# One of four mask penalties computed by ScalarE as a square instead of by VectorE as a comparison

## The edit

ScalarE, right behind its conversion of the adjacency, computes the penalty of edge type 1 from the 32-bit adjacency as (ROOT * adj - ROOT)^2, which is 0 for adj = 1 and at least 2^56 elsewhere. VectorE makes the other three, now positive (2^56). TensorE multiplies all four by minus the identity. The next load of the adjacency waits for the square instead of for the conversion, and TensorE waits for the square as well before it adds the penalties.

```diff
-    NEG_INF = -9e15
+    ROOT = 2.0 ** 28
+    SQUARES = 1
...
+        shift = sb("shift", [P, SQUARES])
...
             def load_adj(g):
-                wait(sp, s_adjb, g - 1)
+                wait(sp, s_squares, g - 1)
...
+            for k in range(SQUARES):
+                nc.gpsimd.memset(shift[:, k:k + 1], -ROOT * (k + 1)).then_inc(s_const, 1)
...
                     nc.scalar.activation(adjb, adjt[:, s % 2, :], ACT.Copy).then_inc(s_adjb, 1)
+                    wait(act, s_S, s - 1)
+                    for k in range(SQUARES):
+                        last = nc.scalar.activation(pen[:, s % 2, k, :], adjt[:, s % 2, :], ACT.Square,
+                                                    scale=ROOT, bias=shift[:, k:k + 1])
+                    last.then_inc(s_squares, 1)
...
-                v.tensor_copy(identb[:, :], ident[:, :]).then_inc(s_base, 1)
+                v.tensor_scalar(minusb[:, :], ident[:, :], -1.0, None, ALU.mult).then_inc(s_base, 1)
...
-                    for k in range(K):
-                        last = v.tensor_scalar(pen[:, s % 2, k, :], adjb, float(k + 1), NEG_INF / SLOPE,
+                    for k in range(SQUARES, K):
+                        last = v.tensor_scalar(pen[:, s % 2, k, :], adjb, float(k + 1), ROOT * ROOT,
                                                ALU.not_equal, ALU.mult)
...
                     pe.wait_ge(s_pen, g + 1)
+                    pe.wait_ge(s_squares, g + 1)
                     for t in range(T):
-                        last = mm(psS[:, t, :], identb[:, :], pen[:, g % 2, :, t * D:(t + 1) * D],
+                        last = mm(psS[:, t, :], minusb[:, :], pen[:, g % 2, :, t * D:(t + 1) * D],
                                   start=False, stop=True)
```

More of the change, by code:

```diff
@@ L101, in gnn_then_moe @@
         pen = late[:, (K + 6) * C:(2 * K + 6) * C].bitcast(bf16).rearrange("p (q k c) -> p q k c", q=2, k=K)
-        identb = sb("identb", [P, P], bf16)
+        minusb = sb("minusb", [P, P], bf16)
         stats = sb("stats", [P, 2, 2, T, 3])
@@ L235, in gnn_then_moe @@
         s_pen = sem("s_pen")
+        s_squares = sem("s_squares")
         s_sel = sem("s_sel")
@@ L295, in gnn_then_moe @@
         s_z = [sem(f"s_z{i}") for i in range(S)]
-        CONSTS = 10
+        CONSTS = 11
         AT = 2 * T * E
```

## The computation

```python
def gnn(hidden, adj, a0, a1, a2, a3):            # hidden = layernorm(x), 128 graphs of 128 nodes, D = 128
    def edge_score(a):
        s = jnp.einsum('bid,bjd->bij', hidden * a, hidden)
        return jax.nn.leaky_relu(s, 0.2)
    e0, e1, e2, e3 = (edge_score(a) for a in (a0, a1, a2, a3))
    alpha = jnp.where(adj == 1, e0, -9e15)
    alpha = jnp.where(adj == 2, e1, alpha)
    alpha = jnp.where(adj == 3, e2, alpha)
    alpha = jnp.where(adj == 4, e3, alpha)
    return jnp.matmul(jax.nn.softmax(alpha, axis=-1), hidden)

x = x + gnn(layernorm(x), adj, a0, a1, a2, a3)
x = x + moe(layernorm(x), ...)     # 16 experts, top 2, hidden 256: not touched by the change
```

## Where the time went without the edit

| | |
|---|---|
| time, median of 3 (lowest to highest) | 766.11 us (765.59 to 768.0) |
| the profiled execution: time, span | 766.92 us, 764.7 us |
| PE busy (span) | 689.2 us, 90% |
| DVE busy | 517.7 us, 68% |
| ACT busy | 384.9 us, 50% |
| POOL busy | 530.3 us, 69% |
| granted TensorE clock, mean | 0.976 |

### Its profile

One profiled execution on the slowest core, in us unless ns is written; L12 is line 12 of the kernel. 1 busy time (PEld: TensorE's weight loads), 2 busy tenths in 40 slices (PEclk: granted clock), 3 DMA queues, 4 the chain that ended last, 5 costly groups with the idle time before them and its releaser, 6 DMA issues.

```text
span 764.7 us, 17656 instructions
## 1 busy us (share of the span) xinstructions
PE 689.2 (90%) x4422; PEld 563.4 (74%) x4423; DVE 517.7 (68%) x1770; ACT 384.9 (50%) x947; POOL 530.3 (69%) x668
## 2 busy tenths in 40 slices
PE   4788888888888889679999999999999999999991
PEld 2455555555555556569999999999898999999991
DVE  3889999999999999766655665655444444444441
ACT  5888888888888885233333333333233333333330
POOL 4245888788788787677777766766676666666663
PEclk9999999999999999679999999999999999999996
DMA  6233444453322211086999987675798877788730
GB/s 177 65 97 112 125 126 128 128 134 92 93 90 85 84 48 34 22 251 190 278 313 309 290 260 233 219 250 168 234 306 262 245 224 223 234 251 248 230 111 0
DMA packets 127460, 133.26 MB, mean 174 GB/s; under 512 B 16362, under 2 KB 98545, under 8 KB 127378
## 3 DMA queue, kind: packets, MB, share of 16 engines
q1 hardware_dynamic: 107008, 94.66, 42.0%
q0 software_dynamic: 15616, 34.38, 13.2%
q10 hardware_dynamic: 4754, 3.25, 1.4%
HBM read 52.28 MB, written 41.19 MB: 122 GB/s over the span
## 4 chain that ended last, share of the span: by engine, by line
PE 54%; ACT 21%; issue 13%; POOL 8%; DVE 1%; DMA 0%; POOLq 0%; ACTq 0%; DVEq 0%
PE psS L1124 25%; PE bank L1148 12%; ACT late L628 9%; POOL out_dram L593 8%; ACT late L636 6%; PE bank L1040 5%; ACT h L645 4%; PE bank L1071 4%; PE bank L1138 3%; ACT probT L653 2%; PE bank L995 2%; PE psS L1012 1%; PE bank L1059 1%; DMA X<-in_x_dram 0%; ACT hT L626 0%
## 5 line engine op out<-in xcount | busy, mean ns | idle before, releaser
L1124 PE MATMUL psS<-xT,late 128*128 128x256 f32 (+1 forms) x1280 | 246.7, 340 | 2.1 <-ACT xT L671 1.5
L964 DVE TENSOR_TENSOR hid<-silu,psS 128x512 f32<-128x512 f32 x144 | 99.0, 688 | 169.8 <-PE psS L1124 167.3
L1124 PEld LDWEIGHTS psS<-xT,late 128*128 128x128 f32 x1280 | 199.4, 192 | 18.7 <-issue 1.8
L593 POOL DMA_INDIRECT out_dram<-xin x144 | 141.5, 982 | 67.5 <-issue 61.2
L667 ACT ACTIVATE silu<-psS 128x512 f32<-128x512 f32 x144 | 86.0, 597 | 200.6 <-PE psS L1124 192.4
L581 POOL DMA_INDIRECT second_list<-xin x144 | 142.9, 992 | 53.4 <-issue 49.5
L569 POOL DMA_INDIRECT first_list<-stage,slot x128 | 133.0, 1039 | 50.1 <-issue 36.6
L1148 PE MATMUL bank<-wts,hid 128*128 (+1 forms) x1152 | 152.5, 275 | 0.7 <-issue 0.7
L1148 PEld LDWEIGHTS bank<-wts,hid 128*128 128x128 f32 x1152 | 140.0, 192 | 1.2 <-issue 1.2
L1012 PE MATMUL psS<-late,hT 128*128 128x512 f32 x256 | 117.6, 602 | 2.9 <-ACT late L628 2.8
L977 DVE SCALAR_TENSOR_TENSOR xin<-bank,xin 128x128 f32<-128x128 f32 x288 | 87.3, 344 | 29.1 <-PE bank L1148 27.9
(11 more groups left out here) (154 smaller groups left out, 806.4 us busy)
## 6 DMA issues: line engine op xcount, KB each, us to landing
late<-wts SPq DMA_DIRECT2D x160, 256.0 KB, 3.2
xin<-second_list SPq DMA_DIRECT2D x48, 262.0 KB
X<-in_x_dram SPq DMA_DIRECT2D x32, 256.0 KB, 3.0
late<-in_adj_dram SPq DMA_DIRECT2D x32, 256.0 KB, 3.4
xin<-first_list SPq DMA_DIRECT2D x48, 134.0 KB
xin<-second_list SPq DMA_DIRECT2D x48, 131.0 KB
wts<-in_L_ffn_w_dram SPq DMA_DIRECT2D x48, 128.0 KB
xin<-first_list SPq DMA_DIRECT2D x48, 67.0 KB
```

The costliest lines, as they stand in the source:

```text
L593: pool.indirect_dma_start(out_rows[:, :], bass.IndirectOffsetOnAxis(ap=xin[:, u, k, DEST:DEST + 1].bitcast(i32), axis=0), xin[:, u, k, 0:D ...
L964: v.tensor_tensor(hid[:, w, :], silu[:, w, :], psU[w], ALU.mult).then_inc(s_hid[u % TURNS], 1)
L1124: last = mm(out[:, c * W2 + rows.start:c * W2 + rows.stop], at[:, half * H + c * P:half * H + (c + 1) * P], xT[:, w, rows], start=True, st ...
```

## Timing with the edit

The kernel needs nearly the same time, 0.29% more.

The changed kernel takes 769.07 us (median of 18 runs, 766.74 to 770.96), the kernel before 767.19 us (18 runs, 765.59 to 768.0). The ratio is 1.0029 with a 95% interval of 1.0019 to 1.0038. It is slower by about 2 us, against a forecast of no change.

What follows compares the result with a forecast made beforehand. A ScalarE-TensorE ring was taken to bound the first stage; VectorE's 7 us saving becomes waiting, the square fits idle time, and 0 to 0.5 us is added: 766.2 us predicted, range 764.4 to 767.8 us.

Steps and rivals of the forecast that it cites:

- a ring of waits between ScalarE and TensorE: First stage, 32 steps: transposed h, scaled copies, Exps, transposed probabilities and TensorE's products set a plain step at 8.97 us, unchanged.
- the square fits into ScalarE's idle time: First stage, before the transposed h: the added pass, 0.63 us alone or about 0.5 us behind another, fits 1.53 us idle.
- VectorE's saving, one penalty of four: First stage: 0.22 us a step less on VectorE, about 7 us over 32 steps, outside the ring, becoming longer waiting.
- 0 to 0.5 us for the start and the unfilled steps: The sum of the change's costs, mostly one more constant at the start and the first, unfilled step.
- a reload of ScalarE's function table: First stage, between square and Exps: over 1.5 us added twice a step, 48 us in all, time about 814 us.
- TensorE's work is unchanged: First stage: the change was taken to leave TensorE's work as it was, with no cost put down for it.

## Review

### Why the prediction was wrong

**The main cause.** The change put one more wait into each of 32 steps of TensorE's program, 32 instructions. They cost nothing where they stand: the first stage's step is 8.97 us with and without them. But the program is fetched by DMA in packets of 16 KB, and 32 instructions more bring a later fetch forward from 537.2 to 535.4 us. There it runs together with the last scatter of the first expert round (GpSimd's write of a tile's finished rows to computed places) for which SyncE waits before it loads the second round's rows. One of that scatter's 32 pieces landed 1.79 us after the other 31. The load went out at 538.82 us instead of 537.22, TensorE stood idle for 1.27 us, and then ran at half of its clock for 3.4 us. In the profiled executions TensorE loses 3.08 us there, and the spans differ by 3.1 us. In all five kernels traced (before, changed, and three variants), a pair of scatters during which a fetch began had its last piece over 1 us behind the others in 37 of 67 cases, and without a fetch in 2 of 319. The changed kernel with those 32 waits taken out, and every square left in, measured 766.8 us against 766.91 for the kernel before (ratio 0.9996, 0.9987 to 1.0005). The kernel before with 32 redundant waits put in, and no square, measured 769.2 us (1.0025, 1.0016 to 1.0034), nearly the loss of the change (1.0029). With 128 more instructions instead of 32 the fetch began at 531.6 us, ahead of that scatter's first signal, and the time was 767.06 us (1.0002, 0.9993 to 1.0011).

**Right: a ring of waits between ScalarE and TensorE sets the first stage's step, and the change doesn't lengthen it.** A plain step was 8.97 us before and is 8.97 us now.

**Right: the square fits into ScalarE's idle time.** It was priced at 0.63 us, as the conversion beside it, and takes 0.73 us. It begins 0.52 us behind the conversion (166.99 - 166.47). The idle time before the transposed h fell by 0.61 us, from 1.53 to 0.92 us, where 0.5 us had been forecast. With 0.9 us left the difference didn't matter.

**Right: VectorE's saving, one penalty of four, is worth nothing.** VectorE's wait for the gate's product grew from 7.5 to 13.0 us over 25 steps, and its busy time fell by 6.7 us over the span, near the 7 us forecast.

**Right: 0 to 0.5 us for the start and the unfilled steps.** The second stage begins 0.3 us later. The added constant is no part of it: up to 16 us the two chains of waits agree to 0.01 us. Early in the first stage the chain of the changed kernel does go through the conversion (L620) and the square (L623) to the transposed h (L636):

```profile
21.40 0.52 ACT late L620
21.91 0.61 ACT late L623
22.52 0.49 ACT hT L636
```

Before, the same start of the transposed h was at 22.20 us, so this accounts for it. In the trace of the changed kernel with the 32 waits taken out the second stage begins 0.6 us later than before (330.19 against 329.58), yet its median isn't longer (ratio 0.9996, at most 1.0005, which is 0.4 us). So in the time 0.3 us are neither shown nor excluded.

**Didn't happen: a reload of ScalarE's function table.** That was named as the strongest way to slower, at 814 us. The traces before and after both have two such loads of 1.28 us, at the start and at the passage to the experts, and none between the 32 squares and the Exps. The Trainium skill, ScalarE: Activation LUTs, section Table sets: the hidden batching unit, says that cheap functions such as copy and identity stand in every set. It doesn't name the square there; the trace shows that the square needs no load beside the Exp either.

**Wrong: "TensorE's work is unchanged".** This is the step that failed, together with what the sum left out by it: nothing at all was put down for the second stage, where about 2 us were lost. The products are the same, but the program isn't: it has 32 more wait instructions. The prediction looked at the new wait only for its time in the ring. It ended its account with the first stage, as the diff touches nothing behind it, and took the second stage's 440 us as fixed. That stage has a place with no slack, the passage between the rounds, where the next load waits for the last signal of one pair of scatters. The range of 764.4 to 767.8 us left no room for a move of 2 us there, while the runs of the kernel before alone spread over 2.4 us.

**What stays open.** The profiled execution lost 3.08 us at the passage, and the median lost about 2 us. The runs of the changed kernel spread wider (766.74 to 770.96 us) than those of the kernel before, so presumably not every execution meets the fetch in the same way, but there is a trace of only one. A fetch that meets a scatter doesn't always hold a piece back either: 30 of the 67 pairs of scatters show no gap of over 1 us. Which of the 16 DMA engines carries the fetch isn't in the trace either, so that the late piece lay behind it on the same engine is an inference from the times and not shown.

### What to carry to other kernels

A change that saves time on an engine that itself waits, and pays in another engine's idle time, is worth nothing; one row for each shows it. What it does besides is then all that is left: here 32 waits that another wait already covered, and leaving them out brings the time back to that of the kernel before, not below it. When a change moves the time by a few tenths of a per cent, find the place in the trace where the two kernels part before blaming the lines of the diff; a place that waits for the last landing of one DMA can be far away, and the cheap test is to add instructions that do nothing.

### What the runs showed of the hardware

- The length of an engine's program moves the time of stages that weren't touched. 32 more TensorE instructions, all of them waits in a stage that doesn't get slower, made the time 1.0025 times as long; 128 more, 1.0002 times, which is no change clear of the noise.
- TensorE's instructions come in DMA packets of 16 KB (36 of them in each trace), which took 0.9 to 1.6 us each in this part of the traces. The Trainium skill, Runtime: NRT & Kernel Launch, section Terms, says that the instruction memory is refilled in blocks of 16 KB; the packets in these traces have that size.
- Such a fetch can hold back one of another transfer's 32 pieces, at the passage by 1.8 us in two profiles of five. Over all five, the last piece came more than 1 us behind the others in 37 of 67 pairs of scatters that a fetch met, and in 2 of 319 that none met.
- An idle time of 1.2 to 1.3 us of TensorE, at the end of a stretch in which it also waited 0.34 us, was followed by a stretch at half of the clock, 3.4 us long. Between 540 and 546 us the mean granted clock was 0.72 in both kernels with the late piece, and 1.00 in the three without, where the idle times at this place were 0.34 and 0.58 us.
- ScalarE's square from int32 to bf16 with a bias from memory took 0.73 us over 128x512; the plain conversion 0.64 us.
